# Renumbering the tokens inside a chunk of an attention and mixture-of-experts kernel, so that a partition holds four neighbouring tokens

**Trace summary.** The page is one execution under the profiler, slowest core; times in us unless marked ns, Lnnn a source line. Parts: engine busy times, 40 slices in busy tenths (PEclk is TensorE's granted clock), DMA queues, the critical chain, the costliest instruction groups (busy, mean ns, idle before and its releaser), DMA issues.

```text
span 580.5 us, 16632 instructions
## 1 busy us (share of the span) xinstructions
PE 542.9 (94%) x4820; PEld 419.0 (72%) x4821; DVE 346.8 (60%) x1183; ACT 297.5 (51%) x641; POOL 285.9 (49%) x293
## 2 busy tenths in 40 slices
PE   5989999999989999899987999999999999989895
PEld 2445568677657667766545999999988888878684
DVE  2032547698975898578943444444446666655865
ACT  1324463766656575524403666666655555544455
POOL 5000000573767767557770566666665656555400
PEclk9999999999999999899988999999999999999898
DMA  7898987998798899799733454556577777768497
GB/s 255 243 248 219 243 232 191 253 264 247 223 283 261 255 262 410 245 407 347 242 109 87 120 154 153 159 170 184 164 216 228 241 221 230 230 217 278 181 389 264
DMA packets 132221, 135.35 MB, mean 233 GB/s; under 512 B 77128, under 2 KB 115535, under 8 KB 131536
## 3 DMA queue, kind: packets, MB, share of 16 engines
q1 hardware_dynamic: 105984, 87.53, 52.0%
q0 software_dynamic: 12672, 34.10, 15.7%
q10 hardware_dynamic: 13520, 13.13, 7.3%
HBM read 74.79 MB, written 60.96 MB: 234 GB/s over the span
## 4 chain that ended last, share of the span: by engine, by line
PE 59%; DMA 15%; issue 6%; SPq 6%; DVE 6%; POOL 3%; ACT 2%; DVEq 2%; ACTq 1%; POOLq 0%
PE bank L996 49%; PE bank L1355 4%; DMA o_slots<-wgu_sb 4%; DMA wd_sb<-o_slots 3%; DMA prod<-expert_rows 3%; PE bank L1408 2%; DMA wsgu_sb<-pick_rows 2%; POOL expert_rows L575 1%; SPq L356 1%; DMA pick_rows<-prod,ids 1%; PE bank L1399 1%; SPq L365 1%; PE bank L1406 1%; SPq L336 1%; PE bank L1044 1%
## 5 line engine op out<-in xcount | busy, mean ns | idle before, releaser
L609 POOL DMA_INDIRECT pick_rows<-prod,ids x134 | 139.2, 1039 | 98.9 <-ACT prod L922 71.5
L575 POOL DMA_INDIRECT expert_rows<-stage,pos x128 | 128.1, 1001 | 57.3 <-issue 35.0
L996 PE MATMUL bank<-prod 128*128 128x128 f32 x1088 | 134.4, 277 | 0.7 <-DVE prod L1834 0.5
L996 PEld LDWEIGHTS bank<-prod 128*128 128x128 f32 x1088 | 128.1, 194 | 1.6 <-issue 1.5
L996 PE MATMUL bank<-wd_sb,wqkv_sb 128*128 128x512 f32 x192 | 92.0, 616 | 6.1 <-DMA wqkv_sb<-in_wqkv 6.0
L1834 DVE COPY prod<-wgu_sb 128x512 f32 x136 | 54.2, 440 | 69.1 <-issue 57.7
L922 ACT ACTIVATE prod<-bank,kept 128x256 f32<-128x256 f32 x136 | 57.4, 470 | 30.9 <-PE bank L996 25.0
L996 PE MATMUL bank<-wd_sb,prod 128*128 x272 | 70.2, 381 | 2.4 <-DVE prod L1852 2.4
L996 PEld LDWEIGHTS bank<-wgu_sb 128*32 128x32 f32 x2048 | 58.7, 136 | 17.3 <-issue 14.0
L996 PE MATMUL bank<-wgu_sb 128*32 128x64 f32 x2048 | 65.8, 297 | 2.7 <-DMA wgu_sb<-k_slots 2.7
L996 PEld LDWEIGHTS bank<-wd_sb,wqkv_sb 128*128 128x128 f32 x192 | 35.3, 195 | 41.6 <-issue 35.7
(11 more groups left out here) (167 smaller groups left out, 693.3 us busy)
## 6 DMA issues: line engine op xcount, KB each, us to landing
prod<-expert_rows SPq DMA_DIRECT2D x136, 132.0 KB
wsgu_sb<-pick_rows ACTq DMA_DIRECT2D x32, 256.0 KB
wgu_sb<-pick_rows SPq DMA_DIRECT2D x12, 512.0 KB, 9.5
wgu_sb<-in_wgu SPq DMA_DIRECT2D x2, 2560.0 KB, 12.9
expert_rows<-pad_rows SPq DMA_DIRECT2D x4, 1056.0 KB
wd_sb<-in_xT SPq DMA_DIRECT2D x8, 512.0 KB, 4.9
q_slots<-wd_sb SPq DMA_DIRECT2D x16, 256.0 KB
k_slots<-wd_sb SPq DMA_DIRECT2D x16, 256.0 KB
```

The source lines that it names most:

```text
L575: pool.indirect_dma_start(xs, bass.IndirectOffsetOnAxis(ap=pos[e % 2][:, i, k:k + 1], axis=0), stage[:, i, k, :], None, bounds_check=XROWS ...
L609: pool.indirect_dma_start(z, bass.IndirectOffsetOnAxis(ap=index[:, j:j + 1], axis=0), rows[:, j, :], None, bounds_check=TOPK * NTOK - 1, o ...
L996: return pe.matmul(dst, lhsT, rhs, start=(k == 0), stop=(k == n - 1))
```

**Starting point.**

| what | value |
|---|---|
| median of three runs | 581.63 us |
| span of the profiled execution | 580.5 us |
| TensorE busy | 542.9 us (94%) |
| VectorE busy | 346.8 us (60%) |
| ScalarE busy | 297.5 us (51%) |
| GpSimd busy | 285.9 us (49%) |
| moved by DMA | 135.35 MB in 132221 packets |
| DMA queue that SyncE issues | 105984 packets, 87.53 MB, 52.0% of 16 engines' span |
| DMA queue that ScalarE issues | 13520 packets, 13.13 MB, 7.3% |
| DMA queue that GpSimd issues | 12672 packets, 34.10 MB, 15.7% |

**Computes.**

```python
def attn(x):                      # x: (4, 1024, 256), H = 16 heads of 16
    Q, K, V = ((x @ W.T).reshape(b, s, 16, 16) for W in (Wq, Wk, Wv))
    scores = einsum('bshd,bstd->bsht', Q, K) / sqrt(16)      # heads against heads of one token
    return einsum('bsht,bstd->bshd', softmax(scores), V).reshape(b, s, 256) @ Wfc.T

def ffn(t):                       # t: (4096, 256); E = 32, I = 128
    scores = sigmoid(t @ router_weight.T)
    # best 2 of 4 groups by scores + bias, then the best 4 experts in them
    topk_w = 2.5 * scores[topk_idx] / sum(scores[topk_idx])
    mixed = sum_k topk_w[k] * ((silu(t @ gate[e].T) * (t @ up[e].T)) @ down[e].T)   # e = topk_idx[k]
    shared = (silu(t @ sgate.T) * (t @ sup.T)) @ sdown.T
    return mixed + shared

x = layernorm(x + attn(x))
x = layernorm(x + ffn(x))
```

**Change tried.** Within a chunk, token 4p + t now sits on partition p of tile t; before it was token 128t + p. So a partition's four rows of `x` are one piece of 4 KB instead of four pieces of 1 KB, and so are its four output rows (a store of two tiles moves pieces of 2 KB). `xT` is laid out to match on the host. The four picks of a token stay one piece of 4 KB in `pick_rows`, and `load_early` still takes pieces of 2 KB; but the picks of neighbouring partitions of a tile lie 16 KB apart, where they were 4 KB apart. The number of transfers and their bytes are unchanged.

```diff
             def load_x(n):
                 sp.dma_start(x_sb[n % 2][:, :, :],
-                             x[n * CT:(n + 1) * CT, :].rearrange("(k p) c -> p k c", p=P))\
+                             x[n * CT:(n + 1) * CT, :].rearrange("(p k) c -> p k c", k=TPC))\
...
             def load_picks(g):
                 for t in range(TPC):
-                    at = (g * TPC + t) * P
-                    sp.dma_start(zt[g][:, t, :, :], z.rearrange("(n k) c -> n k c", k=TOPK)[at:at + P, :, :])\
-                        .then_inc(z_loaded[g][t], 16)
+                    sp.dma_start(zt[g][:, t, :, :], z.rearrange("(n t k) c -> n t k c", t=TPC, k=TOPK)
+                                 [g * P:(g + 1) * P, t, :, :]).then_inc(z_loaded[g][t], 16)
...
-            pool.iota(outid[:, :, :], [[P * TOPK, TPC], [1, TOPK]], base=0, channel_multiplier=TOPK,
+            pool.iota(outid[:, :, :], [[TOPK, TPC], [1, TOPK]], base=0, channel_multiplier=TPC * TOPK,
...
             def load_early(quad, tile, half):
                 act.dma_start(early_z[half][:, :, 0:DM],
-                              z.rearrange("(n a b) c -> n a b c", a=2, b=2)[bass.ds(tile * P, P), :, half, :])\
+                              z.rearrange("(n t a b) c -> n t a b c", t=TPC, a=2, b=2)
+                              [bass.ds((tile // TPC) * P, P), bass.ds(tile % TPC, 1), :, half, :])\
...
             def finish(g, step, first, last):
-                at = g * CT
-                act.dma_start(out[at + first * P:at + last * P, :].rearrange("(t p) c -> p t c", p=P),
+                act.dma_start(out[g * CT:(g + 1) * CT, :].rearrange("(p t) c -> p t c", t=TPC)[:, first:last, :],
                               x1_of(g)[:, first:last, :]).then_inc(S["stored"], 16)
...
-        "xT": x.reshape(CH, CT, KC, P).transpose(0, 3, 2, 1).reshape(CH * P, KC * CT),
+        "xT": x.reshape(CH, P, TPC, KC, P).transpose(0, 4, 3, 2, 1).reshape(CH * P, KC * CT),
```

**Estimate beforehand.** The prediction took TensorE, busy for 542.9 of 580.5 us, to set the pace nearly everywhere. Its terms summed as 581.6 - 0.5 - 0.4 + 0.3, about 581.0 us, with a range of 576.5 to 585.5 us.

**After the run.** Run time went up by 0.66%.

Over nine runs each the changed kernel took a median of 587.66 us (581.83 to 589.04) against 583.35 us (580.26 to 585.14): ratio 1.0066, 95% interval 1.0037 to 1.0095. That is 4.3 us more by the medians. The ratio is estimated from the single runs and isn't the quotient of the medians, which would be 1.0074. The execution that was profiled was the fastest of the nine, 581.83 us with a span of 580.1 us, so the whole of it is no longer than before, and only its stretches say something.

The account below looks back on a forecast made before the run.

Parts of the forecast that it names:

- the stores ahead of the last: Output stores draining beside TensorE's work: picks might land sooner, but TensorE has only 0.04 us of idle time to give back.
- the spacing of the picks: Early and late pick loads: same times expected; if 16 KB spacing ran slower, 3 + 8 us more, about 592 us.
- The larger pieces of x: Loads of x in pieces of 4 KB, feeding a norm the chain does not wait for: 0 to 1 us gained.
- The last output store: Two tiles, 256 KB, behind ScalarE's last work, landing in about 2.2 us: pieces of 2 KB gain 0.2 to 0.5 us.
- The early loads' addresses: ScalarE issuing 32 early loads with a few more register operations each: may cost up to 0.5 us.
- The sum: Whole kernel: 581.6 - 0.5 - 0.4 + 0.3, about 581.0 us.

Follow-up runs that it names:

- spaced picks: Kernel before with the change's placing of picks (16 KB between neighbouring partitions' picks) and its late and early loads: 583.62 us, ratio 1.0001.
- x alone: Kernel before with only the loads of x in pieces of 4 KB, x laid out on the host so partitions keep their tokens: 580.81 us, ratio 0.9981.
- order alone: Kernel before with the change's token order and placing of picks, but x loads and output stores in pieces of 1 KB: 582.82 us, ratio 1.0032.
- dense picks: Changed kernel with picks placed, loaded and issued as in the kernel before, 4 KB apart: 585.93 us, ratio 1.0058 against the kernel before.
- dense loads: Changed kernel with late and early loads reading picks 4 KB apart, scatters still writing the new places: 585.97 us, ratio 1.0041 against the kernel before.

**Why the prediction was wrong.**

The prediction gave 581.0 us, at most 585.5 us, and no difference beyond 1%; measured were 587.66 us and a ratio of 1.0066 (1.0037 to 1.0095). The change stayed within 1%, but on the slow side and beyond the range.

**The main cause that the runs show: the output stores, in pieces of 4 KB instead of 1 KB, delay the late loads of picks that run beside them.** The late loads are the twelve of 512 KB that `load_picks` issues behind the expert loop. With the larger pieces the end of the kernel is about 2.4 us longer, of 4.3 us measured; the rest is open. In the kernel before with the changed stores alone, the ratio was 1.0075 (1.0046 to 1.0104). The whole time doesn't settle it, since the changed kernel with its stores put back measured 1.007 beside it; the ends of the traces do. Eleven traces split cleanly by the size of a store's piece, whatever else was edited:

| output stores | late loads of picks land (median us) | large stores land | first late load's issue to the end | last scatter to the end |
|---|---|---|---|---|
| pieces of 1 KB (kernel before, again unchanged; spaced picks; x alone; order alone; change with stores put back) | 9.5 to 10.5 | 11.6 to 12.2 | 31.4 to 33.1 | 35.0 to 36.2 |
| pieces of 4 KB (change, again; change with dense picks; with dense loads; stores alone) | 11.4 to 14.0 | 7.7 to 8.7 | 34.3 to 34.6 | 37.1 to 38.6 |

The rows of the table have six and five traces. The means of the last column are 35.35 and 37.7 us, so the end is 2.35 us longer with the larger pieces, 0.4% of 583 us. In three of the five traces with large pieces (stores alone, dense picks, dense loads) the late picks are what holds the end up, for 38.1 us on average from the last scatter: VectorE waited 5.6 to 7.9 us in total for them and TensorE 1.3 to 2.8 us for VectorE's additions. In the other two, those of the whole change, it is a dip of the clock, told below.

The transfers share 16 engines that are about nine tenths busy there. A packet of the late loads has 4 KB; a packet of the stores had 1 KB and now has 4 KB as well, so that the same 4.19 MB go in 1296 packets instead of 4240. Two traces match in all but the stores, the kernel before and the same with the changed stores alone, both with a span of 583.8 us and a granted clock of 0.94 in the stretch. Between them the stores went from 11.7 to 8.7 us and the loads from 10.5 to 13.9 us: the stores' gain stands against a loss of the loads. The stretch from the first late load's issue to the end went from 31.6 to 34.3 us. The loads matter, since VectorE adds their picks and TensorE sums them; the stores don't, but for the last one.

The Trainium skill, DMA: Bandwidth & Descriptors, section Queues, rings and completion order, says that each engine takes turns between the queues that have work, a packet at a time. The trace agrees: with packets four times as large in one queue that queue's transfers sped up and its neighbour's slowed down. The taking of turns itself isn't seen in these records, only the landings.

**The step that failed** was the one on the stores ahead of the last: "if they free the engines sooner, the picks land sooner", with nothing for TensorE to win. The stores did finish sooner, and the picks landed later. The prediction took larger pieces as less load, where ScalarE's queue kept 7.1% of the engines against 7.3%, so that most of the stores' gain looks like a larger share of the engines. From TensorE's 24.96 busy us of 25 it took only how little there was to gain, and for a loss it looked at the spacing of the picks alone. How little slack the loads had shows elsewhere: in another trace of the kernel before VectorE already waited 5.2 us in total for late picks and TensorE 0.7 us for VectorE; with the changed stores alone these were 7.9 and 2.8 us.

**In the traces of the whole change it is the clock that makes the end longer.** In both traces of it TensorE's granted clock dipped just as the sums began. The second group of four matmuls on the first picks, from the timeline of the first trace (start, us):

```profile
546.33 1.92 PE L1407 MATMUL bank<-stage,ident 128*128 128x256 f32 x4
```

The same group in the kernel before:

```profile
547.84 1.03 PE L1408 MATMUL bank<-stage,ident 128*128 128x256 f32 x4
```

1.92 against 1.03 us is near the ratio of the two levels, 1.2 GHz for 2.4. Ahead of the sums the engine had sat idle for 2.4 us, in the second trace for 2.8 us. The windows of 13 us from the last scatter (the kernel before, then the changed one) show 1.00 and 0.87 of full clock:

```profile
545.00:558.00 13.00, 12.26 (x58) 10.60 (x57) 10.90 (x46) 6.99 (x17) 0.93 (x1) 1.00 0.78 282
```

```profile
543.00:556.00 13.00, 11.92 (x48) 10.25 (x49) 10.96 (x47) 7.05 (x17) 0.97 (x1) 0.87 0.77 266
```

The dip of the first trace puts the sums 1.7 us later (the four first tiles take 6.94 us from 544.08 on, against 5.26 us from 546.03 on), and the picks, also late, then keep nobody waiting long: VectorE waited 2.1 us for them. So in these two traces the end is set by TensorE, not by the late picks, and the 1.6 us from 35.5 to 37.1 us are the dip's. What the late picks would have cost there without it isn't shown. With the dip the end came 34.6 us after the first late load's issue, and in the three traces without it 34.3 to 34.6 us. Whether the change makes the dip likelier is open: the traces with an idle time of 2.3 to 2.4 us at the same place but other edits, stores alone and x alone, had no dip there.

**The larger pieces of x** were given 0 to 1 us of gain. Alone they measured 0.9981 (0.9955 to 1.0007); the interval holds 1 us of gain and also zero.

**The last output store** was given 0.2 to 0.5 us of gain. It lands in 2.0 us for 2.2: right, at the low end.

**The spacing of the picks** was expected to leave their times alone, and was the forecast's strongest way to be slower, by 11 us. Alone it measured 1.0001 (0.9973 to 1.0028), with late loads at 10.0 us, where two traces of the kernel before have 9.5 and 10.5. The step was right. Its "9.5 us each" was the median of twelve loads that landed in 3.6 to 15.5 us. The Trainium skill, DMA: Bandwidth & Descriptors, section Latency and other measured facts, reports lower rates for rows at pitches of 2 MiB and more; no run here has such a pitch.

**The early loads' addresses** were to cost ScalarE's queue up to 0.5 us in all. The issue of one became shorter, 384 ns instead of 565 ns, in every kernel with the new addresses. No gain from it could be measured.

**The sum** of 0.5 and 0.4 us gained and 0.3 us lost lacked the one loss that the traces show, 2.4 us at the end. It also started from 581.6 us, the median of three runs, where nine gave 583.35 us. From there the same sum gives 582.8 us, still 4.9 us short of 587.66 us: the base accounts for 1.7 us of the miss, the end of the kernel for 2.4 us, and the last 2.5 us are open.

**What stays open.** 2.35 us at the end are 0.4%; the change measured 0.66% and 0.36% in two comparisons. With the stores put back the changed kernel still measured 1.007 (1.0044 to 1.0096), with an end of 35.0 us as before. That ratio and the 1.0075 of the stores alone come from one session, in which eleven runs of the kernel before lay between 579.06 and 580.88 us, where those on the other chip went up to 588.99 us; if that was chance, both ratios are too high. Its loads of x are cleared by their own run. The new order of the tokens is not: alone it measured 1.0032 (0.9999 to 1.0065), on another chip. The trace shows no place for such a cost, since the last scatter of picks is issued at 543.7 and 543.8 us in these two kernels and at 545.0 and 547.6 us in two traces of the kernel before; but both traces are of executions faster than their kernel's median. So a part of up to 3.8 us (0.65%, the end of the interval) from the order of the tokens is neither shown nor excluded. If it were real it should add to the stores' share in the whole change, where 1.0036 and 1.0066 are no more than the stores' 1.0075; the intervals are too wide to rule it out by that.

**What to carry to other kernels.**

Where two queues loaded the same DMA engines, here the size of a transfer's pieces also set its share against its neighbour. So before making pieces of a transfer larger, see who runs beside it and which of the two somebody waits for; larger pieces belong to the transfer on the critical path, and a store that nobody waits for may be better off with small ones. A TensorE that is busy all the time doesn't prove that its loads have slack: look at when they land against when they are used, in more than one trace.

**What the runs showed of the hardware that wasn't expected.**

- The stores of 512 KB landed in 11.7 us in pieces of 1 KB and in 8.7 us in pieces of 4 KB when the loads of picks ran beside them, and those loads went from 10.5 to 13.9 us, though the stores' own packets took less engine time (23.2% for 26.8% of the 45 us from 545 us on, for 4.19 MB).
- The issue of an early load on ScalarE's queue took 565 ns with one dynamic index and 384 ns with two dynamic indices and an access pattern of one more dimension.
- Executions of one unchanged kernel spread from 577.6 to 588.99 us on one chip (64 runs in two sessions) and from 579.06 to 580.88 us on another (11 runs). The mean granted clock hardly tells them apart: within the second group it goes from 0.983 to 0.996.
